# Slot attention: GpSimd's key scaling waits for the unit's attention, and two of the first four loads stand behind the row loads

### Which function is being tuned?

```python
def _L1_xattn_ref(slots, P, ...):          # slots: layer norm of x; P: ctx_1024
    Pn = rmsnorm(P, input_norm_w)
    k_proj = Pn @ Wk.T
    v_proj = Pn @ Wv.T
    for _ in range(3):
        sn = rmsnorm(slots, slot_norm_w)
        q_proj = sn @ Wq.T
        scores = einsum('bkd,bmd->bkm', q_proj, k_proj) * SCALE
        attn = softmax(scores, axis=-2)
        attn = attn / (sum(attn, axis=-1, keepdims=True) + EPS)
        updates = einsum('bkm,bmd->bkd', attn, v_proj)
        slots = gru_cell(updates, slots, ...)
    return slots
```

### What was edited?

GpSimd waits, in every unit behind `invert_norm`, until both halves' attention of this unit is there, before it scales the coming keys. In the block for weights SyncE issues the loads of quads 0 and 1 only; those of quads 2 and 3 are issued during the layer norm, each behind the row load of its quad.

```diff
                 sp.wait_ge(pad_set, 1)
-                for k in range(4):
+                for k in range(2):
                     load_media(sp, 4 * k, 0, k, first_loaded[k])
                 sp.wait_ge(w_loaded, 80)
...
             sp.wait_ge(rows_stored, 16)
             for k in range(4):
                 load_rows(sp, 4 * k, k)
+                if k >= 2:
+                    load_media(sp, 4 * k, 0, k, first_loaded[k])
...
                 invert_norm(u)
                 if isinstance(u, int) and u == 0:
                     first_keys(pool, GB // 2, GB)
+                pool.wait_ge(attn_ready, 2 * u + 2)
                 for n, b in coming(g, i):
                     prepare(g + 1, 1 - p, b)
```

### Where does the old version spend its time?

The page is one execution under the profiler, slowest core; times in us unless marked ns, Lnnn a source line. Parts: engine busy times, 40 slices in busy tenths (PEclk is TensorE's granted clock), DMA queues, the critical chain, the costliest instruction groups (busy, mean ns, idle before and its releaser), DMA issues. The chain is left out here.

```text
span 2723.2 us, 80429 instructions
## 1 busy us (share of the span) xinstructions
PE 2452.9 (90%) x32396; PEld 1900.6 (70%) x32396; DVE 1627.0 (60%) x4015; ACT 1117.5 (41%) x2893; POOL 729.5 (27%) x1567
## 2 busy tenths in 40 slices
PE   6999999989999999999999999785688888768988
PEld 4888888873446899999999999432455556543644
DVE  2777777756885444444444444174577777775954
ACT  2878787861001223223222222311444444434556
POOL 0777777740000000000000000000654444403620
PEclk7999999999999999999999999797888888887989
DMA  2111111116000000000000000103333333300000
GB/s 77 36 33 31 32 31 32 32 44 189 1 1 7 7 14 9 9 9 14 9 9 15 9 9 7 41 1 89 113 94 95 94 94 103 85 1 8 3 9 31
DMA packets 74025, 104.02 MB, mean 38 GB/s; under 512 B 5384, under 2 KB 62992, under 8 KB 72720
## 3 DMA queue, kind: packets, MB, share of 16 engines
q1 hardware_dynamic: 73744, 99.80, 12.4%
HBM read 91.00 MB, written 8.65 MB: 37 GB/s over the span
## 5 line engine op out<-in xcount | busy, mean ns | idle before, releaser
L982 ACT COPY a_v_sb<-banks 128x512 f32<-128x512 f32 x256 | 169.1, 661 | 546.5 <-PE banks L909 546.5
L998 DVE SCALAR_TENSOR_TENSOR a_q_sb<-banks,a_ks_sb 128x512 f32<-128x512 f32 x256 | 177.1, 692 | 266.9 <-PE banks L909 266.9
L909 PE MATMUL banks<-a_xnc_sb,xT_sb 128*64 128x128 f32 x4096 | 269.8, 274 | 7.3 <-DMA a_xnc_sb<-a_xn 6.7
L909 PE MATMUL banks<-a_xnc_sb,a_wv_sb 128*64 128x128 f32 x4096 | 268.6, 273 | 0.0
L1088 POOL COPY e_share_sb<-e_weight_sb 128x32 f32<-128x32 f32 (+1 forms) x8 | 1.6, 212 | 989.1 <-SPq L1043 921.9
L952 PE MATMUL banks<-a_out_sb,a_wo_sb 64*128 64x128 f32 x4096 | 261.2, 278 | 0.9 <-DVE a_xc_sb L1019 0.9
L952 PEld LDWEIGHTS banks<-a_out_sb,a_wo_sb 64*128 64x128 f32 x4096 | 238.1, 188 | 9.2 <-DVE a_out_sb L1008 1.0
L909 PEld LDWEIGHTS banks<-a_xnc_sb,xT_sb 128*64 128x64 f32 x4096 | 233.4, 138 | 9.9 <-issue 8.2
L909 PEld LDWEIGHTS banks<-a_xnc_sb,a_wv_sb 128*64 128x64 f32 x4096 | 233.9, 137 | 0.0
L786 PE MATMUL banks<-a_xn_sb,a_wk_sb 128*64 128x512 f32 x1024 | 221.7, 596 | 2.4 <-PEq L97 2.4
L803 DVE SCALAR_TENSOR_TENSOR a_acc_sb<-banks,a_acc_sb 128x512 f32<-128x512 f32 x248 | 171.6, 692 | 41.5 <-PE banks L786 41.5
(11 more groups left out here) (292 smaller groups left out, 5023.6 us busy)
## 6 DMA issues: line engine op xcount, KB each, us to landing
s_keysT_sb<-ctxT SPq DMA_DIRECT2D x32, 516.0 KB
s_row_rstd_sb<-s_key_rows SPq DMA_DIRECT2D x32, 516.0 KB, 10.2
x_raw_sb<-ctx SPq DMA_DIRECT2D x128, 128.0 KB, 2.1
s_raw_sb<-ctx SPq DMA_DIRECT2D x32, 510.0 KB
a_wo_sb<-a_wo SPq DMA_DIRECT2D x2, 2048.0 KB, 32.8
xT_sb<-xT SPq DMA_DIRECT2D x1, 2048.0 KB, 7.8
a_wk_sb<-a_wk SPq DMA_DIRECT2D x1, 2048.0 KB, 10.0
a_x<-xT_sb SPq DMA_DIRECT2D x1, 2048.0 KB, 14.6
```

The source lines that it names most:

```text
L909: last = pe.matmul(bank[r * LD:(r + 1) * LD, i * LN:(i + 1) * LN], w[:, h * LD:(h + 1) * LD], xnc[k][:, r, :], start=True, stop=True)
L982: act.copy(v[:, :, g * HB:(g + 1) * HB], v_bank[g % 2][:, :].rearrange("p (h n) -> p n h", n=LN)).then_inc(v_kept, 1)
L998: dve.scalar_tensor_tensor(q[:, :, g * HB:(g + 1) * HB], q_bank[g % 2][:, :].rearrange("p (h n) -> p n h", n=LN), 0.0, sums, ALU.max, ALU. ...
```

### What were the times without the change?

| | us |
|---|---|
| Time, median of 3 | 2722.15 |
| The profiled execution's own time | 2726.19 |
| Its span in the trace | 2723.2 |
| PE busy over the span | 2452.9 (90%) |
| DVE / ACT / POOL busy over the span | 1627.0 / 1117.5 / 729.5 |
| POOL scaling of `s_keys` (L1351), 128 times | 114.0, 890 ns each |
| POOL scaling of `s_keysT` (L1345), 128 times | 99.9, 780 ns each |

### What was predicted before the run?

One chain through all engines was taken to bound the rounds, with GpSimd's inverse norm a short link. 2722 + 190 for the delayed inverse norm - 14 for slow TensorE - 12 for moved loads = 2886 us, range 2855 to 2930.

### Faster or slower?

The edit cost 7.3% of the run time.

| | us |
|---|---|
| Before, beside it on the same chip | 2721.89 (2720.21 to 2723.72) |
| After | 2919.81 (2917.5 to 2923.09) |
| Ratio | 1.0728, 95% interval 1.0709 to 1.0746: 197.9 us slower |
| Span of the profiled execution after | 2921.3 |

The inverse norms mark the units, so their first and last starts give the length of the rounds. This is the row of all inverse norms after, with what GpSimd waited for and who waited for them; it answers to the earlier trace rows.

What follows compares the result with a forecast made beforehand.

Steps and rivals of the forecast that it cites:

- The mechanism: GpSimd in the rounds: the wait puts 4.80 us of key scaling before the next inverse norm, 4.97 us more per three-batch unit.
- the 14 us taken off for slow TensorE: Rounds: the mean unit, 10.71 us against 9.32, is partly one of slow TensorE, whose later scores hide some delay; minus 14.
- the first term: Delay in the rounds from scaling ahead of the inverse norm: 139 + 45 + 6 = 190 us over all units.
- the clock's term: Slow TensorE in the rounds: its later scores hide some of the delay, so 14 us were taken off.
- The moved loads: Block with the weights: it can end some 14 us sooner without the later quads' loads; 12 us taken as gain.
- The other side: Rounds: if the inverse norm were not awaited, the time would be 2700 us; chance of faster 0.02.

### Why was the prediction right, and which term was mis-sized?

The measured 2919.8 us lies in the range of 2855 to 2930, 34 us above the 2886 named as likeliest. The mechanism was right; one term had the wrong sign.

**The main cause: the next unit's inverse norm stands behind the key scaling in GpSimd's order.** The prediction said that the wait puts 4.80 us of scaling onto the chain, because the inverse norm, which ScalarE's copy of the scores needs, comes after it. The kernel with the wait alone took 2934.2 us (ratio 1.077 to before). The changed kernel with the wait kept, and only the inverse norm moved ahead of the scaling, took 2709.1 us, as fast as the kernel with the moved loads and no wait (2709.9 us). That one swap of order takes back the whole loss. In the trace of the changed kernel ScalarE's copy of the scores waits 270.2 us for the inverse norm; before, it waited only for TensorE.

**The size of it.** The prediction had 9.32 + 4.97 = 14.29 us for a unit that scales three batches at full TensorE clock. The runs bear this out. In the kernel with TensorE kept busy by extra matmuls 26 of the 28 such units last 14.1 to 14.6 us, ten of them 14.13 to 14.15. In the changed kernel the first scaling unit of the second to the seventh group, ahead of which TensorE waited only 0.4 to 0.7 us, takes 14.13 to 14.59. In the kernel with the extra matmuls units of four batches take 15.6 to 16.0, and units that scale nothing 9.72 at full clock. With the first unit's 13.1 and a fixed length for each kind, the rounds would be 13.1 + 28 x 14.14 + 7 x 15.86 + 11 x 9.72 = 627 us, against 13.1 + 46 x 9.33 = 442 before: an estimate of 185 us more, where the prediction had 190.

**The term that was mis-sized: the 14 us taken off for slow TensorE.** The prediction reasoned that where TensorE is slow its late scores hide a part of the delay, and took 14 us off. Measured against the estimate above, the rounds had 503.6 - 442 = 61 us too much before and 715.1 - 627 = 88 us after: 27 us added instead of 14 taken off. The error of 41 us, less the 5 by which the first term was too large and less the 0.7 that the stage's start gave back beyond the 12 foreseen, gives about the miss of 34.

Not all of the 61 us is clock. Before, 15 of the 28 units of three batches ran at a granted clock of 0.99 or more and still took 9.32 to 11.36 us, 10.03 in the mean; one cause is VectorE's attention multiplication, which 12 times in 96 took 1.2 us instead of 0.55 beside GpSimd, and never in the changed kernel. With the mean of such full-clock units for each kind (those with the wait taken from the kernel with the extra matmuls) the rounds would be about 467 us before and 633 after: an estimate of 167 us for the order and 45 for the clock. By either count the clock's term had the wrong sign.

The reason is the new gap. TensorE idles 4.8 to 5.2 us in a unit of three batches, and 6.3 to 6.5 in one of four, where before it idled at most 3.3 us at a stretch in the rounds. In one such unit of the changed kernel the granted clock was 0.99 for the first 4.1 us of the idle time and then 0.50 for 6.6 us: the matmuls behind the gap run at 1.2 instead of 2.4 GHz (the score matmuls in 1.09 us against 0.64; granted clock of the rounds 0.82 against 0.88 before). With four extra matmuls of 512 columns filling each gap the clock was 0.93, the rounds 646.3 instead of 715.1 us, and the kernel took 2853.6 us (ratio to before 1.0479 instead of 1.0728). The Trainium skill, page "TensorE: Matmul & The Clock Gate", section "HAM oscillation — how this bites in real kernels", tells of the same thing, a wait in every pass of a loop that is paid again in slow matmuls behind it; the trace agrees, with 16.6 against 14.14 us for a unit. The prediction named less clock as what widens its range upward, but left it out of the sum, although 26 of the 47 units before already had a granted clock under 0.99, with much shorter idle times. So the measured time, 34 us above the likeliest one, lies in the part of the range that was left for the clock.

**The moved loads.** The prediction gave them 12 us: SyncE's last issue held the block open until 1892.92, and without quads 2 and 3 the block can close 14 us sooner. Measured, and counted from the stage's first transfer (which came 0.8 us sooner by itself): the block closes 13.4 us sooner, and the first key scaling and the first inverse norm come 11.9 us sooner. From the store of the inverse norms to the loads that wait for it now pass 9.65 us instead of 8.36, which is most of what is lost of the 13.4. With the loads alone the kernel was 0.57% faster (ratio 0.9943, interval 0.9921 to 0.9965).

**The other side** asked for an inverse norm that nobody waits for, and about 2700 us. The kernel with the inverse norm ahead of the scaling comes near that case: ScalarE still waits for the inverse norm, 77.3 us in all, but not for the scaling, and it took 2709.1. In the changed kernel ScalarE waits 270.2 us, so the condition does not hold there.

### What carries over to other kernels?

In these traces GpSimd works through its instructions in the order in which they are written, so a new wait on it holds back everything behind the wait (the inverse norm started 5.9 us after its input was there). Look for the short instruction behind the waiting bulk work that somebody else needs, and put it first: here a 0.69 us power of 128x2 elements behind 4.4 us of scaling cost about 200 us. When a change opens a gap of several microseconds on TensorE in each unit, add the slow matmuls behind the gap to the sum: here filling the gaps gave back 68.8 us over 35 units, about 2 us for each.

### What did the runs show that was not expected?

- Filling TensorE's gap with 3.7 us of useless matmuls made the unit shown 2.7 us shorter (16.83 to 14.14; 16.08 to 14.43 in the mean of the three-batch units), and the kernel 66 us faster than without them (ratio to the kernel before 1.0479 against 1.0728).
- Holding the scaling back behind the attention was expected to cost about 0.5 us per unit even with the inverse norm ahead. At full clock it does cost: 9.72 us for a unit without scaling against 9.33, and 10.15 to 10.32 for one of three batches (ten units), where with the scaling beside the attention it was 9.32 to 11.36 (fifteen units, 10.03 in the mean). The rounds are only 1.6 us longer than with the loads alone (507.9 against 506.3), but at a granted clock of 0.91 against 0.86, which by these unit lengths hides a part of what the wait costs; why the clock was higher is open.
- The attention's multiplication of 86x384 took 649 ns in the mean before, 653 with the loads alone, and 560 to 565 in the traces where the scaling waits for it (the changed kernel, and the one with the inverse norm ahead). The mean hides two cases: 81 of the 96 before took about 0.55 us, and 12 took 1.2. In one of these the multiplication started 0.02 us behind a scaling instruction; in the unit that the prediction read, it started first, and the scaling instruction took 1.18 us instead of 0.83:

```profile
1955.11 0.83 POOL L1351 TENSOR_TENSOR s_keys_sb<-s_raw_sb,s_key_rstd_sb 86x384 f32<-86x384 f32 x1
1955.13 1.22 DVE L1796 TENSOR_TENSOR s_attn_sb<-s_less_sb,s_rtotal_sb 86x384 f32<-86x384 f32 x1
...
2094.77 0.55 DVE L1796 TENSOR_TENSOR s_attn_sb<-s_less_sb,s_rtotal_sb 86x384 f32<-86x384 f32 x1
...
2094.83 1.18 POOL L1351 TENSOR_TENSOR s_keys_sb<-s_raw_sb,s_key_rstd_sb 86x384 f32<-86x384 f32 x1
```

The Trainium skill, page "GPSIMD Engine Reference", section "Specifications", has GpSimd's SBUF interfaces shared with VectorE, with contention when a VectorE instruction reads two SBUF inputs (SBUF is the core's on-chip memory), as this one does; the trace agrees. Over the 96 multiplications it is 8.6 us of VectorE's time, small beside the 211 that the order cost with the clock behind it.
